# Retention scores in the four 32-row groups of the tensor array

## The edit

The six products of a head are folded into three passes of two, 32 rows each. Head j of a round lies in rows 32j to 32j+31, so the four heads fill the 128 rows. A round's scores are now 12 matmuls of a 32-row contraction in place of 4 of 96 rows: pass 0 of the four heads, then pass 1, then pass 2, added up in the bank of each head. Each head in pass 0 waits for the mask that frees its bank, and each is announced to VectorE after its pass 2. The stacks are now loaded with one transfer for each head and pair of parts (96 an image) in place of one for each four heads (24 an image).

```diff
-STACK = len(K_PART) * KD
+FOLDS = len(K_PART) // 2
...
-        stacks = L1["stacks"].bitcast(BF16).rearrange("p (s h n) -> p s h n", s=2, h=HEADS)
+        stacks = L1["stacks"].bitcast(BF16).rearrange("p (s g f n) -> p s g f n", s=2, g=GROUPS, f=FOLDS)
...
-                heads = slice(g * PER_GROUP, (g + 1) * PER_GROUP)
                 dst, which = ((q_st, Q_PART), (k_st, K_PART))[s]
                 for r, c in enumerate(which):
-                    sp.dma_start(dst[r * KD:(r + 1) * KD, heads], by_row[:, heads, s, c, :]).then_inc(stacked[g], 16)
+                    for j in range(PER_GROUP):
+                        at = ROWS * j + KD * (r % 2)
+                        sp.dma_start(dst[at:at + KD, g, r // 2, :], by_head[PER_GROUP * g + j, :, s, c, :])\
+                            .then_inc(stacked[g], 16)
...
-                for j in range(PER_GROUP):
-                    head = PER_GROUP * g + j
-                    since(pe, masked, b * UNITS + ((r - 1) * PER_GROUP + j + 1))
-                    pe.matmul(banks[:, j, :], k_st[0:STACK, head, a * P:(a + 1) * P], q_st[0:STACK, head, halves(qh)],
-                              start=True, stop=True).then_inc(scores, 1)
+                for f in range(FOLDS):
+                    for j in range(PER_GROUP):
+                        rows = slice(ROWS * j, ROWS * (j + 1))
+                        if f == 0:
+                            since(pe, masked, b * UNITS + ((r - 1) * PER_GROUP + j + 1))
+                        last = pe.matmul(banks[:, j, :], k_st[rows, g, f, a * P:(a + 1) * P], q_st[rows, g, f, halves(qh)],
+                                         start=(f == 0), stop=(f == FOLDS - 1))
+                        if f == FOLDS - 1:
+                            last.then_inc(scores, 1)
```

More of the change, by code:

```diff
@@ L172, in build @@
         L1 = carve([("table", HEADS * BAND), ("cos", L), ("sin", L), ("row", GROUPS * L),
-                    ("stacks", 2 * HEADS * L // 2), ("v", BLOCKS * HEADS * KD), ("p", 4 * HALF), ("a", 4 * HALF)])
+                    ("stacks", 2 * GROUPS * FOLDS * L // 2), ("v", BLOCKS * HEADS * KD), ("p", 4 * HALF), ("a", 4 * HALF)])
         L2 = carve([("staged", SLOT_GROUP * EXPERT_WORDS), ("xg", SLOT_GROUP * C),
@@ L598, in _ @@
             assert (len(consts), len(weights)) == (CONST_DMAS, WEIGHT_DMAS)
-            by_row = parts_dram.ap().rearrange("(h d) s c n -> d h s c n", d=KD)
+            by_head = parts_dram.ap().rearrange("(h d) s c n -> h d s c n", d=KD)
             def spill_parts(m, s):
@@ L650, in retention @@
                     for signal in stacked:
-                        sp.wait_ge(signal, b * (16 * 2 * len(K_PART)) + 16 * 2 * len(K_PART))
+                        sp.wait_ge(signal, b * (16 * 2 * HEADS // GROUPS * len(K_PART)) + 16 * 2 * HEADS // GROUPS * len(K_PART))
                     spill_parts(b + 1, 0)
@@ L1025, in score @@
                 if r % (HALVES * BLOCKS) == 0:
-                    pe.wait_ge(stacked[g], b * (16 * 2 * len(K_PART)) + 16 * 2 * len(K_PART))
-                for j in range(PER_GROUP):
-                    head = PER_GROUP * g + j
-                    since(pe, masked, b * UNITS + ((r - 1) * PER_GROUP + j + 1))
-                    pe.matmul(banks[:, j, :], k_st[0:STACK, head, a * P:(a + 1) * P], q_st[0:STACK, head, halves(qh)],
-                              start=True, stop=True).then_inc(scores, 1)
+                    pe.wait_ge(stacked[g], b * (16 * 2 * HEADS // GROUPS * len(K_PART)) + 16 * 2 * HEADS // GROUPS * len(K_PART))
+                for f in range(FOLDS):
[7 more added lines that the diff above has]
+                            last.then_inc(scores, 1)
             def mix(b, r):
```

## The computation

```python
q = (xf @ Wq.T).reshape(B, L, H, KD).transpose(0, 2, 1, 3)
k = (xf @ Wk.T * SCALING).reshape(B, L, H, KD).transpose(0, 2, 1, 3)
vr = (xf @ Wv.T).reshape(B, L, H, HD).transpose(0, 2, 1, 3)
qr = theta_shift(q, sin_q, cos_q)
kr = theta_shift(k, sin_k[None, None], cos_k[None, None])
qk = jnp.einsum('bhqd,bhkd->bhqk', qr, kr) * mask[None]
den = jnp.clip(jax.lax.stop_gradient(jnp.abs(qk)).sum(-1, keepdims=True), 1.0, 50000.0)
qk = qk / den
out = jnp.einsum('bhqk,bhkd->bhqd', qk, vr).transpose(0, 2, 1, 3)
...
```

## Where the time went without the edit

| | before |
|---|---|
| median of the timed executions | 3594.76 us (3589.24 to 3597.49) |
| the profiled execution, first to last instruction | 3587.3 us |
| TensorE matmul busy | 2796.5 us (78%) |
| VectorE busy | 2459.9 us (69%) |
| ScalarE busy | 1736.3 us (48%) |
| scores, line 1030 | 1024 matmuls, 290.8 us busy |
| masks, line 2146 | 1024 instructions, 635.2 us busy, 682 ns each |
| norms, line 1053, the group that the page shows | 1024 records, 148.7 us busy, 655 ns each |
| TensorE in 640 to 775 us | 122.29 of 135 us busy, granted clock 0.94 |
| VectorE in 640 to 775 us | 104.50 of 135 us busy |

### One profiled run, no edit

The page is one execution under the profiler, slowest core; times in us unless marked ns, Lnnn a source line. Parts: engine busy times, 40 slices in busy tenths (PEclk is TensorE's granted clock), DMA queues, the critical chain, the costliest instruction groups (busy, mean ns, idle before and its releaser), DMA issues. The chain is left out here.

```text
span 3587.3 us, 50191 instructions
## 1 busy us (share of the span) xinstructions
PE 2796.5 (78%) x14044; PEld 1282.7 (36%) x14044; DVE 2459.9 (69%) x4132; ACT 1736.3 (48%) x3381; POOL 1459.1 (41%) x1164
## 2 busy tenths in 40 slices
PE   5999998998996466266663568788869999998748
PEld 1222222222221133155552346666633444443212
DVE  4887777877885488799992876666552554545567
ACT  2987877877896466244442334454444222221000
POOL 1211211211200045689996622222007777777600
PEclk9999999998998677599996577777779999999879
DMA  8355155154250221176663001111012111110015
GB/s 254 96 153 162 41 158 153 46 163 112 79 147 13 77 78 67 72 218 190 193 196 119 24 18 43 31 31 31 15 43 70 35 37 34 37 28 14 4 59 222
DMA packets 237360, 319.51 MB, mean 89 GB/s; under 512 B 53356, under 2 KB 173388, under 8 KB 236632
## 3 DMA queue, kind: packets, MB, share of 16 engines
q1 hardware_dynamic: 211544, 296.85, 27.1%
q0 software_dynamic: 25600, 20.17, 3.1%
HBM read 170.16 MB, written 146.75 MB: 88 GB/s over the span
## 5 line engine op out<-in xcount | busy, mean ns | idle before, releaser
L1509 PE MATMUL banks<-arena 128*128 128x512 bf16 x1904 | 439.8, 383 | 38.8 <-DVE arena L2648 38.8
L2146 DVE TENSOR_TENSOR arena<-banks,arena 128x512 f32<-128x512 f32 x512 | 317.6, 682 | 90.8 <-PE banks L1030 70.5
L940 POOL TENSOR_TENSOR arena<-arena 128x256 f32<-128x256 f32 x144 | 355.0, 2497 | 28.7 <-ACT arena L1818 28.5
L2146 DVE TENSOR_TENSOR keys<-banks,arena 128x512 f32<-128x512 f32 x512 | 317.6, 682 | 66.7 <-PE banks L1030 45.1
L1696 ACT ACTIVATE arena<-arena 128x512 f32<-128x512 f32 x512 | 287.8, 619 | 137.0 <-DVE arena L2146 88.7
L1030 PE MATMUL banks<-arena 96*128 96x512 bf16 x1024 | 290.8, 399 | 50.9 <-DVE arena L2146 39.2
L986 POOL DMA_INDIRECT arena<-dst_dram,edges_now x272 | 271.1, 997 | 82.9 <-issue 82.6
L986 POOL DMA_INDIRECT arena<-src_dram,edges_now x272 | 271.1, 997 | 80.3 <-issue 79.1
L1696 ACT ACTIVATE keys<-keys 128x512 f32<-128x512 f32 x512 | 280.7, 616 | 47.0 <-PE banks L1053 37.3
L1509 PEld LDWEIGHTS banks<-arena 128*128 128x128 bf16 x1904 | 184.7, 99 | 300.4 <-issue 63.3
L1875 ACT ACTIVATE arena<-arena,mx 128x128 f32<-128x128 f32 x256 | 99.6, 391 | 331.4 <-DVE mx L2456 331.4
(11 more groups left out here) (420 smaller groups left out, 5569.1 us busy)
## 6 DMA issues: line engine op xcount, KB each, us to landing
sorted_dram<-zeros SPq DMA_DIRECT2D x8, 8192.0 KB, 27.6
arena<-in_w SPq DMA_DIRECT2D x150, 384.0 KB, 3.8
arena<-parts_dram SPq DMA_DIRECT2D x192, 128.0 KB, 4.8
experts_dram<-keys SPq DMA_DIRECT2D x64, 256.0 KB, 2.0
keys<-experts_dram SPq DMA_DIRECT2D x8, 2048.0 KB, 8.5
parts_dram<-nodes SPq DMA_DIRECT2D x16, 768.0 KB, 3.3
slot_out_dram<-zeros SPq DMA_DIRECT2D x8, 1280.0 KB, 30.2
arena<-sorted_dram SPq DMA_DIRECT2D x150, 64.0 KB, 2.9
```

The source lines that it names most:

```text
L940: pool.tensor_tensor(slot_hid[:, j % RING], slot_silu[:, j % RING], slot_up[:, j % RING], ALU.mult)\
L1509: pe.matmul(banks[:, bank, :], still[:, at + u, first * LOWS:(first + 8) * LOWS], hot[:, at + u, :], start=False, stop=False, skip_group_c ...
L2146: dve.tensor_tensor(p_slots[r % 2][:, j, :], banks[:, j, :], table[:, PER_GROUP * g + j, at:at + HALF], ALU.mult).then_inc(masked, 1)
```

## Timing with the edit

Change in run time: +1.2%.

The changed kernel takes 3640.31 us (median of 4, 3637.68 to 3640.67) against 3596.12 us before (median of 4, one execution more than above): ratio 1.0124, 95% interval 1.011 to 1.0139. It is slower by 44 us, where 20 us were predicted and 3690 us was the upper bound; the direction held, the size did not.

The account below looks back on a forecast made before the run. TensorE was taken to bound most retention rounds. About 1.3 us lost an image, 10 us over eight, plus about 8 us of transfers at the start and a few later made about 20 us slower: 3615 us, range 3570 to 3690 us.

Parts of the forecast that it names:

- the row groups run side by side and three passes cost some 0.75 us: Retention scores on TensorE: three passes of about 0.21 us each cost some 0.75 us, against four matmuls in 0.96 us.
- A gap of 0.7 us on VectorE and a loop of 3.18 us in rounds without other work: Last mask, then 0.06 + 0.21 + 0.43 = 0.7 us, then 2.48 us of masks: 3.18 us.
- rounds which TensorE bounds win 0.21 us each: Some 14 rounds an image with a long piece of other work stay bound by TensorE and win 3 us.
- the loss of the rounds without other work: In 8 rounds an image the loop is 0.35 us worse than 2.83 us, or 2.8 us.
- some 5 rounds in which TensorE waits for VectorE: Retention rounds of an image that lose about 0.3 us each, 1.5 us.
- The three groups of the sum: Per image: 8 rounds lose 2.8 us, some 14 win 3 us, some 5 lose 1.5 us; about 1.3 us lost.
- the strongest rival: Other work on VectorE fills the 0.7 us gap in nearly every round, TensorE's gain stays: about 3555 us; faster had 0.26.
- the transfers add about 8 us at the start and a few us later: Stack loads, 0.46 us of queue each: 24 in place of 6 before the first image, later ones mostly hidden.

## Review

### Why the direction was right and the size wrong

In each round TensorE writes the scores of four heads into four banks, and VectorE multiplies them by their masks and so frees the banks for the next round; an image has 32 rounds. The main cause of the slowdown is the order of the passes: no head's scores are ready until two passes after VectorE's last mask of the round before, so VectorE stands idle for 0.70 us between two sets of masks, also in rounds in which it had no gap at all before. The change to TensorE's scores is best read against a kernel with the same 96 transfers and the same number of TensorE's instructions, in which each head is cut into three pieces of columns and still waits only for its own mask. It stands at 1.0027 of the kernel before, the changed kernel at 1.0124, each against the kernel before timed beside it: 0.97%, or 35 of the 44 us, lie in row passes and their order, TensorE's own saving already taken off. With the order alone changed, so that head 0 has its three passes before head 3 waits, the kernel gains 0.57%, 20 us. The same loss of overlap with one pass, all four heads made to wait for the last mask in the kernel before with the 96 transfers, also cost 20 us (1.0010 against 0.9955), although this kernel saves some 5 us in rounds 0 to 2 behind the jumps of TensorE's loop. How the other 15 of the 35 us divide was not measured.

Point by point:

- That the row groups run side by side and three passes cost some 0.75 us: right, twelve matmuls take 0.76 us where four of 96 rows took 0.96.
- A gap of 0.7 us on VectorE and a loop of 3.18 us in rounds without other work: right, 0.70 us and 3.18 to 3.19 us.
- That rounds which TensorE bounds win 0.21 us each, and that this and the loss of the rounds without other work about cancel: right as a sum. Rounds 3 to 17 and 28 to 31 together take 78.2 us before and 78.3 us after. Round by round the win is uneven, 0.01 us in round 4 and 0.64 us in round 16.
- That some 5 rounds in which TensorE waits for VectorE lose about 0.3 us each, 1.5 us an image: this is the step that failed, a term that was mis-sized, with 5.7 us an image in its place. The three groups of the sum (8, 14 and 5 rounds) also cover only 27 of the 32 rounds of an image, so five were put at nothing without a reason. Rounds 18 to 27, in which VectorE also has the statistics and the rounding for the convolution of another image, lose these 5.7 us, and six of the ten lose 0.72 to 1.16 us each. Where VectorE bounds and has no work between two sets of masks, it had no gap at all before (2.40 us from masks to masks), and pays the whole gap (3.17 us). Other work on VectorE, which was to fill the gap in the strongest rival, did not fill it here: it makes VectorE the engine that bounds, and the gap comes on top (round 19, with such work behind its masks, goes from 5.03 to 5.79 us). These rounds lose 34 us in images 1 to 6; the other rounds gain 3 us, so that the six images lose 31 us. A part of it is TensorE's clock: in image 4, after a wait of 2.58 us ahead of the scores of round 27, the clock was granted at the lower of its two levels, 1.2 GHz, and a norm (TensorE's sums of the absolute values) took 1.94 us in place of 1.06. The kernel before waited 2.11 us at the same place and kept the upper level, 2.4 GHz; it kept it in two of six images (3.08 us for round 27; 4.55 to 5.76 us in the others), the changed kernel in none (5.60 to 6.00 us). Over rounds 18 to 27 the clock stood at the lower level for 9.6 us an image before and for 14.8 us after. As it is half the upper one, these 5.2 us more cost at most 2.6 us directly, an estimate: the clock is the smaller part of the 5.7 us. The stretch of round 27 in either kernel, the changed one first (stretch and its length; PE, weight load, VectorE, ScalarE, GpSimd busy; granted clock; transfers' share; GB/s):

```profile
732.50:736.30 3.80, 3.80 (x21) 1.13 (x12) 2.48 (x4) 3.75 (x5) 0.00 (x0) 0.50 0.33 71
```

```profile
707.00:710.50 3.50, 3.50 (x28) 1.12 (x24) 2.91 (x6) 3.46 (x5) 0.00 (x0) 1.00 0.75 165
```

- That the transfers add about 8 us at the start and a few us later: the start is 5.6 us later, but in the images the sign was wrong. With the small transfers put into the kernel before, alone, it took 3582.7 us, 0.45% or 16 us less.
- Not in the sum at all: the number of instructions. Twelve matmuls and weight loads a round, without the order of the passes, cost 0.72%, 26 us, over the same transfers with four. In the traces 16 of these lie in rounds 0 to 2 of images 3 to 6, right behind the jump of TensorE's loop; the rest, in rounds 3 to 27, was not followed to a cause.

So the 44 us are -16 us of transfers, +26 us of more instructions and +35 us of passes and their order, each the difference of two ratios times 3596 us: 0.9955, 1.0027, 1.0124. The first two largely cancel, which is luck, as neither the gain of the one nor the cost of the other was foreseen; and this is why the rounds after the jump look the same before and after (17.3 and 16.3 us). The intervals of the ratios are 0.15 to 0.2% to either side, so each share is good to about 9 us.

What the code does was seen in its effect: TensorE stalls for 2 to 3 us after its loop jumps back, with nothing shown that it waits for, only in the images behind a jump. The code is fetched while it runs: the 2048 matmuls and 2048 weight loads that the change adds are 16 packets more of 16 KB each, 64 bytes an instruction, two packets in each of the eight images. The packets of the code queue q8 in the traces tie the stall to the fetch. In image 4 of the changed kernel a packet starts at 616.66 us and takes 0.98 us; TensorE stops at 616.93 us and goes on at 619.07 us. Its stall behind each of the four jumps begins 0.1 to 0.3 us after a packet starts and ends 1.2 to 1.4 us after that packet has ended. With four equal waits, which make the loop shorter, no packet starts in images 3 to 6, and rounds 0 to 2 take 10.6 us in each of them, with large transfers and with small. With the small transfers, 9 packets an image go with 11.8 us (12.7 us where only the first pass was left) and some 11 with 16 us.

The Trainium skill, page "Runtime: NRT & Kernel Launch", section "Instruction fetch mechanics", says that instructions stream in blocks of 16 KiB, and that a taken branch to a block not at hand forces a fetch before execution goes on. The traces agree with both: every packet of q8 has 16384 bytes, and the stall of 2.13 us comes with such a packet.

The stall costs more than its own length, as the clock falls with it: rounds 0 to 2 of images 3 to 6 have the lower level for 8.5 us on average before and 6.8 us in the changed kernel, and not at all in the kernel before with the small transfers. Why large transfers lengthen the stall was not tried. The kernel before issues twelve of 128 KB in just these 7 us, and its first two packets of code behind the jump take 1.52 us on average, against 1.11 us with the small transfers; that the two compete is likely and open. How much of the 35 us is the lower clock can be bounded by an estimate from one trace of each kernel: over the retention layer the changed kernel has it for 136 us and the kernel with the three pieces of columns for 126 us, so that it costs at most 5 us of the 35 directly.

### What to carry to other kernels

When several accumulations are interleaved pass by pass, the engine gains its matmul time once a round, but the consumer gets its first block only when all passes but the last are through for all: price the gap between the consumer's last release and its next block, and count it in full in every round in which the consumer had no gap. Look for these rounds in the stretch where the consumer also has other work, not in the average. And count instructions: in a loop, more of them can show up as a stall behind the jump that no duration of an instruction tells of.

### What the runs showed of the hardware that was not expected

- 96 transfers of 32 KB served the kernel better than 24 of 128 KB, though they hold the issuing queue four times as long (34.41 us for 72 against 8.27 us for 18): rounds 0 to 2 behind the jump of TensorE's loop took 11.8 us for 17.3, and the clock stayed at its upper level there.
- Twelve matmuls in four row groups take 0.76 to 0.77 us in either order, pass by pass or staggered; the five matmul times in place of three that were expected of the staggered order did not appear.
- Waiting four times for the same value in place of four values shortened TensorE's code so far that its loop was not fetched again: no packet of code in images 3 to 6, in place of nine in each, and 68 packets in place of 88 in the whole run. The stall behind the jump was gone (10.6 us for rounds 0 to 2, as in images without a jump).
